# The scaling of two layer norms moved from VectorE to ScalarE in a fused decoder kernel

**Profiler page.** The page is one execution under the profiler, slowest core; times in us unless marked ns, Lnnn a source line. Parts: engine busy times, 40 slices in busy tenths (PEclk is TensorE's granted clock), DMA queues, the critical chain, the costliest instruction groups (busy, mean ns, idle before and its releaser), DMA issues. The chain is left out here.

```text
span 1302.8 us, 16391 instructions
## 1 busy us (share of the span) xinstructions
PE 1101.0 (85%) x5580; PEld 820.5 (63%) x5581; DVE 672.0 (52%) x1402; ACT 335.3 (26%) x669; POOL 294.3 (23%) x336
## 2 busy tenths in 40 slices
PE   4799998937999999991198897689999977799998
PEld 2355555626999999991155555386867765465565
DVE  4775757361222222224887734677676848544422
ACT  2546545201222222220033322303031213211110
POOL 3123223321111111103455200642332410000000
PEclk9898989957999999996599999789799978899999
DMA  6000000045454545433111001200000002000000
GB/s 215 1 1 17 1 17 17 1 178 190 166 197 165 195 167 196 166 126 120 49 49 49 1 1 51 89 1 0 0 0 0 1 25 90 16 1 16 16 16 17
DMA packets 30586, 85.32 MB, mean 65 GB/s; under 512 B 5329, under 2 KB 18642, under 8 KB 23762
## 3 DMA queue, kind: packets, MB, share of 16 engines
q1 hardware_dynamic: 27090, 75.37, 16.5%
q0 software_dynamic: 3456, 9.44, 2.1%
HBM read 75.49 MB, written 9.31 MB: 65 GB/s over the span
## 5 line engine op out<-in xcount | busy, mean ns | idle before, releaser
L1012 PEld LDWEIGHTS e_bank_u<-e_x_feat,e_w 128*128 128x128 f32 x1248 | 147.6, 195 | 4.3 <-issue 1.3
L1012 PE MATMUL e_bank_u<-e_x_feat,e_w 128*128 128x128 f32 x1248 | 148.1, 278 | 1.8 <-ACT e_x_feat L1036 1.8
L1023 PE MATMUL e_bank_o<-moe_w,e_h_feat 128*128 x624 | 141.3, 380 | 0.6 <-DVE e_y_tok L1115 0.6
L1023 PEld LDWEIGHTS e_bank_o<-moe_w,e_h_feat 128*128 128x128 f32 x624 | 115.7, 190 | 14.9 <-issue 1.0
L1107 DVE SCALAR_TENSOR_TENSOR e_h_feat<-e_tanh,e_bank_u 128x512 f32<-128x512 f32 x78 | 53.7, 688 | 130.3 <-ACT e_tanh L1044 130.3
L1044 ACT ACTIVATE e_tanh<-e_bank_u 128x512 f32<-128x512 f32 x78 | 46.6, 597 | 213.8 <-PE e_bank_u L1012 213.8
L974 POOL DMA_INDIRECT e_x_tok<-xm_rows,e_slot_token x40 | 38.0, 951 | 243.8 <-PE e_bank_x L1001 236.2
L1613 POOL TENSOR_TENSOR g_qbd<-g_q_feat,g_head 128x1024 f32<-128x1024 f32 x32 | 73.3, 2296 | 56.8 <-DVE g_q_feat L1803 37.0
L308 PE MATMUL bank_a<-h_feat,win 128*128 128x512 f32 x144 | 69.8, 628 | 5.6 <-DVE gate L655 5.6
L1671 PEld LDWEIGHTS g_bank_y<-g_v_tok,g_att 128*128 128x128 f32 x512 | 65.1, 206 | 2.9 <-issue 2.9
L1115 DVE COPY e_y_tok<-e_bank_o 128x256 f32<-128x256 f32 x39 | 16.6, 425 | 95.4 <-PE e_bank_o L1023 95.4
(11 more groups left out here) (371 smaller groups left out, 1889.5 us busy)
## 6 DMA issues: line engine op xcount, KB each, us to landing
e_w<-in_moe_w SPq DMA_DIRECT2D x39, 1024.0 KB, 4.9
moe_w<-in_moe_w SPq DMA_DIRECT2D x8, 1024.0 KB, 8.9
slot_out<-e_y_tok SPq DMA_DIRECT2D x39, 128.0 KB, 1.9
moe_w<-in_ffn_w SPq DMA_DIRECT2D x3, 1024.0 KB, 9.1
xm_rows<-xm_tok SPq DMA_DIRECT2D x4, 512.0 KB, 3.0
k_v_feat<-in_ctx_feat SPq DMA_DIRECT2D x4, 512.0 KB, 4.3
s_w<-in_switch_w SPq DMA_DIRECT2D x2, 1024.0 KB
c_c_tok<-in_ctx SPq DMA_DIRECT2D x4, 512.0 KB, 4.1
```

The lines of the kernel that those rows point to most:

```text
L1012: last = nc.tensor.matmul(bank_u[b][n][:, f, :], w1[b][:, k, P * (HALF * n + f):P * (HALF * n + f + 1)], x_feat[:, b, k, :], start=(k == 0 ...
L1023: last = nc.tensor.matmul(bank_o[1 - b][:], h_feat[:, 1 - b, f, :], w2[:, bass.ds(e, 1), f, :].rearrange("p a d -> p (a d)"), start=(f == ...
```

**Starting point.**

- median of 3 runs: 1306.95 us (1304.21 to 1311.22)
- profiled execution, its own time: 1304.53 us
- its span in the profile: 1302.8 us
- TensorE (PE) busy: 1101.0 us, 85%
- VectorE (DVE) busy: 672.0 us, 52%
- ScalarE (ACT) busy: 335.3 us, 26%
- GpSimd (POOL) busy: 294.3 us, 23%
- stretch 637 to 678 us: PE 28.21 us busy, granted clock 0.78
- stretch 678 to 719 us: PE 36.67 us busy, granted clock 0.96
- stretch 719 to 766 us: PE 42.80 us busy, granted clock 1.00

**Task.**

```python
def _layernorm(x, axis=-1, eps=1e-05):
    m = jnp.mean(x, axis=axis, keepdims=True)
    v = jnp.var(x, axis=axis, keepdims=True)
    return (x - m) / jnp.sqrt(v + eps)

# x and ctx_2048: (16, 128, 256) float32
x = x + mamba_and_moe(_layernorm(x))
x = x + wkv(time_decay, time_first, k=_layernorm(x), v=ctx_2048)   # recurrent mixing
x = x + switch(_layernorm(x))                                      # two experts of eight per token
x = x + ...                                                        # second layer, three lines

# wkv, for each channel, w = -exp(time_decay), u = time_first, over the 128 steps t:
y_t = (e1 * aa + e2 * v_t) / (e1 * bb + e2)      # e1, e2: exponentials of the state and of u + k_t
aa, bb = e1b * aa + e2b * v_t, e1b * bb + e2b

# switch, H = 256, F = 1024, the same w1 and w2 for all slots:
probs = softmax(n @ router_w.T); top_p, top_i = top_k(probs, 2); keep = place in the expert < 64
h = gelu(n @ w1.T + b1) @ w2.T + b2
out = sum over the two choices of  keep * top_p * h
```

**Modification.** The mean and variance stay on VectorE, which now also writes the negated mean. GpSimd takes the root and then multiplies it with the negated mean, which gives a shift per row. ScalarE computes X times root plus shift for four sequences, in `normed`; VectorE no longer waits for the root before it goes on. For the second norm `normed` stands behind `keep_out` 1, for the first norm of the next group between `keep_out` 2 and 3.

```diff
--- before.py
+++ after.py
@@ -1131,7 +1131,7 @@
 
         sem = g.sem
         stats, mean_var, halves = sb("k_stats", P, GROUP, 6), sb("k_mean_var", P, GROUP, 2), sb("k_halves", P, 4, GROUP)
-        small = sb("k_small", P, 4, GROUP)
+        small, shift = sb("k_small", P, 4, GROUP), sb("k_shift", P, GROUP)
         n_tok, n2_tok = sb("k_n_tok", P, GROUP, D), sb("k_n2_tok", P, GROUP, D)
         v_feat = sb("k_v_feat", P, KD, GROUP, P)
         time_decay, time_first = sb("k_time_decay", P, KD), sb("k_time_first", P, KD)
@@ -1168,7 +1168,7 @@
         n2_ready, nT_ps, nT_used = sem("k_n2_ready"), sem("k_nT_ps"), sem("k_nT_used")
         gathered, moe_added = sem("k_gathered"), sem("k_moe_added")
         up_ps, hid_ready, out_ps, out_used = sem("s_up_ps"), sem("s_hid_ready"), sem("s_out_ps"), sem("s_out_used")
-        VEC_START, VEC_NORM, VEC_STEPS = 5, 7, 26
+        VEC_START, VEC_NORM, VEC_STEPS = 5, 8, 28
         block = ctx.enter_context(nc.Block())
 
         def bodies(eng, body):
@@ -1198,7 +1198,11 @@
 
             def root(n):
                 pool.wait_ge(var_ready, n)
+                if n > 1:
+                    pool.wait_ge(n_ready if n % 2 == 0 else n2_ready, n // 2 * GROUP)
                 p.tensor_tensor(small[:, 1, :], small[:, 0, :], g.neg_half[:, 0:GROUP], ALU.pow).then_inc(rstd_ready, 1)
+                pool.wait_ge(rstd_ready, 2 * n - 1)
+                p.tensor_tensor(shift[:], small[:, 2, :], small[:, 1, :], ALU.mult).then_inc(rstd_ready, 1)
 
             def gather(i):
 
@@ -1314,6 +1318,13 @@
                 act.wait_ge(out_ps, i * GROUP + (j + 1))
                 s.copy(out[:, i * GROUP + j, :], bank_out[j % 2][:]).then_inc(out_used, 1)
 
+            def normed(i, part, out, ready):
+                act.wait_ge(rstd_ready, i * 4 + (2 * part + 2))
+                for j in range(GROUP):
+                    s.activation(out[:, j, :], g.X[:, i * GROUP + j, :], ACT.Identity, scale=small[:, 1, j:j + 1],
+                                 bias=shift[:, j:j + 1]).then_inc(ready, 1)
+            normed(0, 0, n_tok, n_ready)
+
             def body(i, ffn, more):
                 act.wait_ge(kT_ps, i + 1)
                 for k in range(KD):
@@ -1325,11 +1336,15 @@
                     gelu(i - 1)
                     keep_out(i - 1, 0)
                     keep_out(i - 1, 1)
+                normed(i, 1, n2_tok, n2_ready)
                 act.wait_ge(nT_ps, i + 1)
                 for k in range(KD):
                     s.copy(g.xm_feat[:, k, bass.ds(i * GT, GT)], bank_t[k][:]).then_inc(nT_used, 1)
                 if ffn:
                     keep_out(i - 1, 2)
+                if more:
+                    normed(i + 1, 0, n_tok, n_ready)
+                if ffn:
                     keep_out(i - 1, 3)
             bodies(act, body)
             route_act(nc, act, g, r)
@@ -1356,16 +1371,15 @@
             dve.wait_ge(consts, 4)
             link = Links(dve, vec, VEC_START)
 
-            def layer_norm(i, part, out, ready):
+            def layer_norm(i, part, first=False):
                 for j in range(GROUP):
                     ins = v.bn_stats(stats[:, j, :], g.X[:, i * GROUP + j, :])
                 link(ins)
                 merge_stats(v, link, stats[:], mean_var, halves)
+                if not first:
+                    dve.wait_ge(rstd_ready, i * 4 + 2 * part)
+                link(v.tensor_scalar(small[:, 2, :], mean_var[:, :, 0], -1.0, None, ALU.mult))
                 v.tensor_scalar(small[:, 0, :], mean_var[:, :, 1], LN_EPS, None, ALU.add).then_inc(var_ready, 1)
-                dve.wait_ge(rstd_ready, i * 2 + (part + 1))
-                for j in range(GROUP):
-                    v.tensor_scalar(out[:, j, :], g.X[:, i * GROUP + j, :], mean_var[:, j, 0:1],
-                                    small[:, 1, j:j + 1], ALU.subtract, ALU.mult).then_inc(ready, 1)
 
             def add_moe(i):
                 dve.wait_ge(gathered, i * (16 * 2 * GROUP) + 16 * 2 * GROUP)
@@ -1380,7 +1394,7 @@
                 dve.wait_ge(moe_added, i * (2 * GROUP) + 2 * GROUP)
                 v.memset(small[:, 3, :], 0.0)
             add_moe(0)
-            layer_norm(0, 0, n_tok, n_ready)
+            layer_norm(0, 0, True)
 
             def body(i, ffn, more):
                 link.restart(i * VEC_STEPS + (VEC_START + VEC_NORM))
@@ -1411,10 +1425,10 @@
                     seqs = bass.ds(i * GROUP + 2 * h, 2)
                     link(v.tensor_tensor(g.X[:, seqs, :], g.X[:, seqs, :], bank_y[h][:], ALU.add))
                 v.memset(small[:, 3, :], 0.0)
-                layer_norm(i, 1, n2_tok, n2_ready)
+                layer_norm(i, 1)
                 if more:
                     add_moe(i + 1)
-                    layer_norm(i + 1, 0, n_tok, n_ready)
+                    layer_norm(i + 1, 0)
                 assert link.n == VEC_STEPS - (0 if more else VEC_NORM), link.n
             bodies(dve, body)
             link = Links(dve, r.link)
```

**After the run.** New time over old: 1.0104, so slower.

| | before | after |
|---|---|---|
| median of four runs each | 1305.58 us (1304.13 to 1311.22) | 1320.34 us (1318.08 to 1322.65) |
| ratio | | 1.0104, 95% interval 1.006 to 1.0148 |
| profiled execution, its own time | 1304.53 us | 1318.08 us |
| span | 1302.8 us | 1316.3 us |
| first statistics of this stage to first statistics of the next | 199.8 us | 210.9 us |

The account below looks back on a forecast made before the run. The prediction took TensorE to bound the stage from the second group on: three hold-ups of about 1.95 us, first-group gain and very-first-norm loss of 0.7 us cancelling, sum +5.9 us to 1312.8 us. It forecast 1312.5 us, range 1307.5 to 1317.

Parts of the forecast that it names:

- What bounds the stage, and where the tiles would be late: From the second group on, TensorE bounds; second norm's scaled tiles hold it up about 1.95 us in each of three groups.
- That this would be all: Whole kernel: TensorE's three hold-ups, 5.9 us, are the entire net cost, giving a sum of +5.9 us, to 1312.8 us.
- The first group: No output products run there; VectorE is spared 1.12 and 1.38 us, leaving about 0.7 us of gain after added costs.
- the very first norm: At the stage's start, only the longer chain applies, which gives about 0.7 us back.
- The first norm of the later groups: The next group's first norm has room behind the third output product and costs nothing.

**Why the prediction was wrong: the wait was sized right, the clock behind it was left out.**

The change made the kernel 1.0% slower, 1320.34 us against 1305.58 (ratio 1.0104, 1.006 to 1.0148), where 1312.5 us and a range up to 1317 had been forecast. The direction was right, but the prediction's sum was 5.9 us and the medians differ by 14.8.

The main cause is a place in ScalarE's list of work. The scaling of the second norm stands behind the copy of the second output product, and that copy waits for TensorE to finish the product; TensorE's next work is the turn of just these scaled tiles. So both engines take turns where they had overlapped. In the second group root and shift are ready at 675.70 us, the scaling starts at 678.46, and its four tiles take 2.08 us. With nothing changed but the order, the scaling ahead of that copy, the kernel took 1308.79 us beside 1306.26 (ratio 1.0016, 0.9987 to 1.0045), and the stage 199.7 us, where it took 199.8 before and 210.9 with the change.

**What bounds the stage, and where the tiles would be late.** The prediction said that TensorE bounds it from the second group on, that VectorE's scaling had slack and taking it away would gain nothing there, and that TensorE would be held up 1.95 us in each of three groups, 5.9 us. The trace shows 2.09, 2.09 and 2.00 us, 6.2 us. This held, for the reason given: the scaling was released by the copy, and not by root and shift.

**That this would be all.** This is the step that failed: the sum took the new wait for the whole cost and priced TensorE's work around it at the full clock; falls of the clock had no term in it. The granted clock fell to 0.50 (1.2 GHz) in all three waiting groups, where it fell in one of them before, and products of 3.72 us took 5.41 us, one of them 6.56. That is 6.7 us instead of 1.7, 5.0 us more, and 6.2 + 5.0 - 0.1 is the 11.1 us by which the stage grew. Two runs bear it out. The change with matmuls that nothing reads, 1.88 us of them, put into each of TensorE's waits kept the wait (2.89 us from product to product, as in the change) and kept the clock at 1.00, and the stage took 204.3 us instead of 210.9, the kernel 1307.99 us (ratio 1.004, 0.9999 to 1.0081). The change run again had slow products in all three groups, four of them, and a stage of 211.0 us, again with 6.7 us in slow products. The trace of the kernel before could have warned: in its third group a product of 5.41 us, at a granted clock of 0.50, stood behind a pause of 2.50 us at the scans.

```profile
...
707.74 0.66 PE L1271 MATMUL k_bank_y<-ident,k_num 128*128 128x128 f32 x4 [2.50 <-DVE k_num L1408]
...
708.95 5.41 PE L1258 MATMUL s_bank_out<-s_w,s_hid 128*128 128x256 f32 x16
...
714.92 3.72 PE L1258 MATMUL s_bank_out<-s_w,s_hid 128*128 128x256 f32 x16
...
```

How much of the 5.0 us the new wait brought is less sure than their sum. Of the slow products, 1.7 us in the first trace of the change and 3.3 us in the second stood directly behind the new wait, the rest behind the wait for the scans, which all these kernels have. Without the new wait such products cost 1.7 us in the kernel before and with the scaling ahead of the copy, but 4.75 us with only the first norm on ScalarE, in one trace each.

The Trainium skill, page "TensorE: Matmul & The Clock Gate", section "What's actually happening", says that the clock is passed at half or at full rate by how busy TensorE has lately been, and that this watch runs freely, so that the moment of a change varies. The traces agree: in stretches of 0.5 us the clock stands at 0.50 or at 1.00 except where it changes, and two traces of the same program have their slow products in different places with the same sum.

**The first group.** The prediction set a gain of 0.7 us by the spared VectorE wait against a loss of 0.7 us by the longer chain of the very first norm, and so nothing. The exponentials of the second group start 41.8 us after the first statistics instead of 41.9, so the sum was right. The very first norm lost 0.9 us (7.35 us from the first statistics to the exponentials instead of 6.48) and the rest of the first group gained 1.0 us. With only the first norm on ScalarE and the second left on VectorE, the spared wait was gone and the longer chain and the exposed table load of 1.28 us stayed, and the same point came at 44.2 us.

**The first norm of the later groups.** It was said to cost nothing behind the third product. Its turn began right behind the fourth product both times, with 1.04 us; right as to waits. The run with that norm alone was still slower, 1313.35 us (ratio 1.0036, 1.0005 to 1.0067): its stage was 5.4 us longer, 2.3 us from the first group and 3.1 us from slow products, in two groups where it was one before. So an expectation that this half alone is free, put on record before that run, was wrong: moved alone, the longer chain of the first norm has no spared wait of VectorE to set against it.

**The rest.** The kernel lost 14.8 us by the medians, 13.5 us between the two traces, and the stage 11.1 us. The prediction started from a median of 1306.95 us, which stood at 1305.58 after a fourth run, and that is 1.4 us of its error. The remaining 3 us are not settled: from this stage's end to the first statistics of the last stage (`f_stats`) it took 311.8 us before, 314.9 us with the change, and between 310.4 and 317.9 us in the other traces, though the program there is the same, so a difference of 3 us there cannot be put down to the change. Which of TensorE's two waits in a group, that for the scans or that for the tiles, tips the clock each time stays open too; slow products were seen behind either.

**What to carry to other kernels.**

Before work is moved to an engine that is idle by its busy share, look at what stands ahead of it in that engine's list: work placed behind an instruction that waits for engine A, and needed by A's next instruction, makes the two take turns, and one place earlier in the list cost nothing here. Look in the trace of before for products that take longer than their equals and for the granted clock beside them; where there are some, price a new pause of TensorE at more than its length. Here three new waits, 6.2 us together, came with 5.0 us more of slow products. When the kernel's times spread as widely as the effect, compare the length of the one stage across traces, and take more than one trace of each kernel where the clock is in play.

**What the runs showed of the hardware.**

A fall of the granted clock can come well behind its pause: in the second group after the change TensorE stood for 1.14 us, turned tiles until 681.0, and ran at 0.50 in the stretch 682 to 684. In the fourth group it came sooner: behind the wait for the scans of 2.41 us the turn of 0.66 us was at the full clock, and the next instructions took 1.18 us instead of 0.69. Either way it was the dense work behind the pause that was slow. In the traces taken, one fall cost 1.65 to 3.33 us in this stage; the pauses of TensorE ahead of them were 1.14 to 2.50 us.

One activation of 128x256 with scale and bias per row took 588 ns (median), and four of them 2.08 us, less than four times that, so they overlap. VectorE took 1.38 us for the same four. The Trainium skill, page "ScalarE: Activation LUTs", section "What ACT_TABLE_LOAD costs", gives 186 ns plus 0.833 ns for each element plus 93 ns for each operand that is read per row. An estimate from these figures for this form is 186 + 213 + 186 = 585 ns, and the 588 ns of the trace agree.
